# One block-attention and MLP kernel: the logits' sums, the residual's sums and their statistics cut into smaller steps, and the program orders of four engines set anew

## The diff under test

VectorE: the four row sums of the logits become four single fillers between the Newton steps and before the scaling. The scaling, r, the statistics and the aggregates go by halves of a group (two tiles each), with waits by halves. The sum of the exponentials comes before the second variance, the inverse follows two short steps behind it, and nmr moves behind the statistics. GpSimd: each step but the output runs one group earlier against the loop, and the scores stand ahead of u. ScalarE: the copy of the probabilities comes before the first logarithm, and the output's tile moves behind hidden layer 2 and two groups later in its order. TensorE keeps its order, written from another starting point. The rings of r, rstd and nmr are eight deep, and the loop has one turn more. Not shown: the indices of these rings and the doubled counts where whole groups are waited for.

```diff
-FIRST, LAST = -4, GROUPS + 4
+FIRST, LAST = -4, GROUPS + 5
...
+def wait_half(eng, sem, g, half):
+
+    eng.wait_ge(sem, 2 * g + half + 1)
...
-        r = [sb(f"r{i}", [P, TG, F]) for i in range(4)]
+        r = [sb(f"r{i}", [P, TG, F]) for i in range(RING)]
...
-                shifted_scores(n + 2)
+                shifted_scores(n + 3)
+                normalised(n - 4)
+                if n == -2:
+                    third_bias()
+                scores(n + 4)
                 if n == -1:
-                    third_bias()
-                normalised(n - 4)
-                if n == 0:
                     pool.wait_ge(b_loaded, 32)
-                residual(n)
-                scores(n + 3)
-                probabilities(n + 2)
+                residual(n + 1)
+                probabilities(n + 3)
...
-            def e_sums(g, tiles):
+            def e_sums(g, s):
                 if real(g):
                     wait_dma(dve, xe_loaded, g, 2)
-                    for s in tiles:
-                        last = V.tensor_tensor_reduce(out=e_junk[:, s, :], in0=xe[g % RING][:, s, :], in1=wa_ps,
-                                                      scale=1.0, scalar=0.0, op0=ALU.mult, op1=ALU.add,
-                                                      accum_out=e_ps[g % 2][:, s:s + 1])
-                    if TG - 1 in tiles:
-                        last.then_inc(e_summed, 1)
+                    tile = V.tensor_tensor_reduce(out=e_junk[:, s, :], in0=xe[g % RING][:, s, :], in1=wa_ps,
+                                                  scale=1.0, scalar=0.0, op0=ALU.mult, op1=ALU.add,
+                                                  accum_out=e_ps[g % 2][:, s:s + 1])
+                    if s == TG - 1:
+                        tile.then_inc(e_summed, 1)
...
-            def scaled_z(g):
+
+            def scaled_z(g, half):
                 if real(g):
                     wait(dve, rstd_made, g)
-                    for s in range(TG):
+                    for s in range(2 * half, 2 * half + 2):
                         last = V.scalar_tensor_tensor(z_ps[g % 3][:, s, :], z_ps[g % 3][:, s, :],
-                                                      rstd[g % 4][:, 0, s:s + 1], g_bc[:, :], op0=ALU.mult, op1=ALU.mult)
+                                                      rstd[g % RING][:, 0, s:s + 1], g_bc[:, :], op0=ALU.mult, op1=ALU.mult)
                     last.then_inc(t_made, 1)
 
-            def r_sum(g):
-                if real(g):
-                    wait(dve, t_made, g)
+            def r_sum(g, half):
+                if real(g):
+                    tiles = slice(2 * half, 2 * half + 2)
+                    wait_half(dve, t_made, g, half)
                     wait(dve, u_made, g)
-                    wait(dve, o_pool_made, g - 4)
-                    wait(dve, o_act_made, g - 4)
-                    V.tensor_tensor(r[g % 4][:, :, :], z_ps[g % 3][:, :, :], u[g % 4][:, :, :], ALU.add).then_inc(r_made, 1)
-
-            def statistics(g):
-                if real(g):
-                    wait(dve, r_made, g)
-                    for s in range(TG):
-                        last = V.bn_stats(stats[g % 2][:, s, :], r[g % 4][:, s, :])
+                    wait(dve, o_pool_made, g - RING)
+                    wait(dve, o_act_made, g - RING)
+                    V.tensor_tensor(r[g % RING][:, tiles, :], z_ps[g % 3][:, tiles, :], u[g % 4][:, tiles, :],
+                                    ALU.add).then_inc(r_made, 1)
+
+            def statistics(g, half):
+                if real(g):
+                    wait_half(dve, r_made, g, half)
+                    for s in range(2 * half, 2 * half + 2):
+                        last = V.bn_stats(stats[g % 2][:, s, :], r[g % RING][:, s, :])
                     last.then_inc(stats_made, 1)
 
-            def mean_variance(g):
-                if real(g):
-                    wait(dve, stats_made, g)
-                    for s in range(TG):
+            def mean_variance(g, half):
+                if real(g):
+                    wait_half(dve, stats_made, g, half)
+                    for s in range(2 * half, 2 * half + 2):
                         last = V.bn_aggr(stat_ps[(g + 1) % 2][:, 2 * (TG + s):2 * (TG + s) + 2], stats[g % 2][:, s, :])
                     last.then_inc(mv_made, 1)
 
             for n in range(FIRST, LAST):
+                exp_sums(n + 2)
+                second_variance(n - 2)
                 first_variance(n - 1)
-                second_variance(n - 2)
-                exp_sums(n + 2)
+                inverses(n + 2)
                 maxima(n + 3)
+                e_sums(n + 4, 0)
                 newton_1(n - 1)
-                inverses(n + 2)
+                e_sums(n + 4, 1)
                 newton_2(n - 1)
-                e_sums(n + 4, (0, 1))
+                e_sums(n + 4, 2)
                 newton_3(n - 1)
+                e_sums(n + 4, 3)
                 if n == 1:
                     dve.wait_ge(b_loaded, 32)
-                scaled_z(n - 1)
-                e_sums(n + 4, (2, 3))
-                r_sum(n - 1)
+                scaled_z(n - 1, 0)
+                scaled_z(n - 1, 1)
+                low_e(n + 4)
+                r_sum(n - 1, 0)
+                r_sum(n - 1, 1)
+                statistics(n - 1, 0)
+                leaky_e(n + 4)
+                statistics(n - 1, 1)
                 mean_times_rstd(n - 2)
-                low_e(n + 4)
-                statistics(n - 1)
-                leaky_e(n + 4)
-                mean_variance(n - 1)
+                mean_variance(n - 1, 0)
+                mean_variance(n - 1, 1)
...
+                sx_copy(n)
                 if n == -2:
                     act.wait_ge(ww1_done, 1)
                     S.activation(WW1[:, :], y2_ps[:, 0:F], ACT.Copy).then_inc(ww1_made, 1)
...
                     third_weights()
                 if n == -1:
                     third_bias()
-                hidden_2(n - 1)
-                sx_copy(n)
-                normalised(n - 4)
                 exponentials(n + 2)
                 squares(n - 1)
                 hidden_1(n)
+                prob_copy(n + 1)
                 first_log(n - 1)
-                prob_copy(n + 1)
                 second_log(n - 2)
                 root(n - 1)
+                hidden_2(n)
+                normalised(n - 5)
...
-            turn(2)
-            layer_1(1)
             for n in range(1, LAST):
+                turn(n + 1)
+                layer_1(n)
                 z_of_sx(n)
                 layer_2(n)
                 attend(n + 1)
                 z_of_y2(n)
-                turn(n + 2)
-                layer_1(n + 1)
```

More of the change, by code:

```diff
@@ L86, in program @@
         lnv, y0 = ([sb(f"{n}{i}", [P, 2, TG]) for i in range(2)] for n in ("lnv", "y0_"))
-        rstd = [sb(f"rstd{i}", [P, 2, TG]) for i in range(4)]
-        nmr = [sb(f"nmr{i}", [P, TG]) for i in range(4)]
+        rstd = [sb(f"rstd{i}", [P, 2, TG]) for i in range(RING)]
+        nmr = [sb(f"nmr{i}", [P, TG]) for i in range(RING)]
         u = [sb(f"u{i}", [P, TG, F]) for i in range(4)]
-        r = [sb(f"r{i}", [P, TG, F]) for i in range(4)]
+        r = [sb(f"r{i}", [P, TG, F]) for i in range(RING)]
         stats = [sb(f"stats{i}", [P, TG, 6]) for i in range(2)]
@@ L237, in normalised @@
                     for s in range(TG - 1):
-                        last = pool.tensor_scalar(o[g % RING][:, s, :], r[g % 4][:, s, :],
-                                                  rstd[(g + 1) % 4][:, 1, s:s + 1], nmr[g % 4][:, s:s + 1],
+                        last = pool.tensor_scalar(o[g % RING][:, s, :], r[g % RING][:, s, :],
+                                                  rstd[(g + 1) % RING][:, 1, s:s + 1], nmr[g % RING][:, s:s + 1],
                                                   op0=ALU.mult, op1=ALU.add)
@@ L342, in second_variance @@
                 if real(g):
-                    wait(dve, mv_made, g)
+                    wait(dve, mv_made, g, 2)
                     V.tensor_scalar(var2[g % 2][:, :], stat(g + 1, 1)[:, 1, :], EPS, None,
@@ L354, in newton_1 @@
                     wait(dve, var1_copied, min(g, GROUPS - 1))
-                    wait(dve, mv_made, g - 1)
+                    wait(dve, mv_made, g - 1, 2)
                     V.scalar_tensor_tensor(pair(half_ps[g % 2])[:, k, :], stat(g, 1)[:, k, :], EPS,
@@ L369, in newton_3 @@
                     wait(dve, corr_made, g)
-                    V.scalar_tensor_tensor(rstd[g % 4][:, k, :], pair(corr_ps[g % 2])[:, k, :], 1.5,
+                    V.scalar_tensor_tensor(rstd[g % RING][:, k, :], pair(corr_ps[g % 2])[:, k, :], 1.5,
                                            y0[g % 2][:, k, :], op0=ALU.add, op1=ALU.mult).then_inc(rstd_made, 1)
@@ L375, in mean_times_rstd @@
                     wait(dve, rstd_made, g + 1)
-                    V.scalar_tensor_tensor(nmr[g % 4][:, :], stat(g + 1, 0)[:, 1, :], -1.0, rstd[(g + 1) % 4][:, 1, :],
```

(12 more changed lines are left out.)

## The program it belongs to

```python
def leaky(x, a):
    return jnp.where(x >= 0, x, a * x)
Wh = h @ W                                   # h: (8, 2048, 128), W: (128, 128)
Whc = Wh.reshape(B, C, k, Fd)                # k = 64
e = leaky(jnp.squeeze(Whc @ a, -1), 0.2)
blocks = adj.reshape(B, C, k, C, k)[:, idx, :, idx, :]     # the 64x64 blocks on the diagonal
blocks = jnp.transpose(blocks, (1, 0, 2, 3))
scores = jax.nn.softmax(blocks * e[..., :, None], axis=-1)
out = jnp.einsum('bcij,bcjf->bcif', scores, Whc)
y = leaky(out @ W1 + b1, 0.01)
y = leaky(y @ W2 + b2, 0.01)
y = y @ W3 + b3
z = y + out
z = (z - mean(z)) / sqrt(var(z) + 1e-5) * ln_g + ln_b
x = _layernorm(x + z, axis=-1)
```

## Where the time went without the edit

| | |
|---|---|
| median of 3 runs | 199.11 us (198.85 to 199.28) |
| the profiled execution | 199.04 us, span in the trace 197.2 us |
| busy, share of the span | DVE 174.2 us (88%), PE 171.1 (87%), ACT 162.6 (82%), POOL 142.9 (72%) |
| chain that ended last, by engine | DVE 62%, issue 12%, POOL 10%, ACT 8%, the rest 8% |
| granted TensorE clock | 0.975 of full speed over the span |

### Profiler output for the unedited kernel

The page is one execution under the profiler, slowest core; times in us unless marked ns, Lnnn a source line. Parts: engine busy times, 40 slices in busy tenths (PEclk is TensorE's granted clock), DMA queues, the critical chain, the costliest instruction groups (busy, mean ns, idle before and its releaser), DMA issues.

```text
span 197.2 us, 4454 instructions
## 1 busy us (share of the span) xinstructions
PE 171.1 (87%) x1013; PEld 123.7 (63%) x1013; DVE 174.2 (88%) x1032; ACT 162.6 (82%) x587; POOL 142.9 (72%) x243
## 2 busy tenths in 40 slices
PE   2758999999999999999999999999999999999400
PEld 1325777667776667766776667766667667777200
DVE  1754589999999999999999999999999999987871
ACT  0624888999999999999999999999999999999621
POOL 4268646788888888888888888888888888876222
PEclk9999999999999999999999999999999999999955
DMA  4697766777798766666666665666631121121113
GB/s 122 149 239 207 200 190 173 222 179 216 199 257 230 199 178 173 171 177 174 170 167 173 186 183 157 178 173 188 174 105 55 53 60 46 31 81 58 55 53 106
DMA packets 70074, 30.11 MB, mean 153 GB/s; under 512 B 20000, under 2 KB 70048, under 8 KB 70048
## 3 DMA queue, kind: packets, MB, share of 16 engines
q1 hardware_dynamic: 68752, 29.44, 54.0%
q10 hardware_dynamic: 1296, 0.40, 1.0%
HBM read 21.43 MB, written 8.39 MB: 151 GB/s over the span
## 4 chain that ended last, share of the span: by engine, by line
DVE 62%; issue 12%; POOL 10%; ACT 8%; SPq 2%; DMA 2%; PE 2%; DVEq 1%; ACTq 0%; POOLq 0%
DVE z_ps L383 13%; DVE stats L399 11%; DVE e_junk L302 10%; DVE r L393 8%; DVE own_ps L406 5%; POOL o L238 4%; DVE own_ps L302 4%; ACT y L516 3%; ACT lnv L508 3%; DMA adj<-in_adj 2%; DVE own_ps L356 2%; DVE var L344 2%; DVE own_ps L363 2%; POOL u L230 1%; SPq L164 1%
## 5 line engine op out<-in xcount | busy, mean ns | idle before, releaser
L238 POOL TENSOR_SCALAR o<-r,rstd,nmr 128x128 f32<-128x128 f32 x96 | 41.9, 451 | 9.7 <-DVE nmr L376 9.7
L575 PEld LDWEIGHTS sx_ps<-pT,x 128*128 128x128 f32 x256 | 31.6, 191 | 18.1 <-issue 18.0
L600 PE MATMUL z_ps<-W3c,y 128*128 128x128 f32 x256 | 37.0, 288 | 6.1 <-ACT y L488 6.0
L230 POOL TENSOR_TENSOR u<-x,b_bc 128x512 f32<-128x512 f32 x32 | 40.9, 1277 | 0.0
L594 PEld LDWEIGHTS z_ps<-Wc,sx 128*128 128x128 f32 x256 | 33.6, 192 | 11.1 <-issue 10.3
L600 PEld LDWEIGHTS z_ps<-W3c,y 128*128 128x128 f32 x256 | 31.0, 191 | 12.7 <-ACT y L488 12.4
L383 DVE SCALAR_TENSOR_TENSOR z_ps<-z_ps,rstd,g_bc 128x128 f32<-128x128 f32 x128 | 36.3, 352 | 1.2
L211 POOL TENSOR_TENSOR prob<-prob,probinv 128x256 f32<-128x256 f32 x32 | 19.6, 613 | 24.0 <-DVE probinv L333 24.0
L302 DVE CUSTOM_DVE_ANT_0 e_junk<-xe,own_ps 128x128 f32<-128x128 f32 x128 | 33.5, 302 | 1.9 <-DMA xe<-in_x 1.9
L496 ACT ACTIVATE sq_junk<-z_ps 128x128 f32<-128x128 f32 x128 | 33.7, 278 | 1.6 <-PE z_ps L600 1.4
L575 PE MATMUL sx_ps<-pT,x 128*128 128x128 f32 x256 | 33.8, 275 | 0.9 <-ACT pT L469 0.9
(11 more groups left out here) (66 smaller groups left out, 251.0 us busy)
## 6 DMA issues: line engine op xcount, KB each, us to landing
xe<-in_x SPq DMA_DIRECT2D x64, 128.0 KB, 3.1
x<-in_x SPq DMA_DIRECT2D x32, 256.0 KB, 3.4
out<-o SPq DMA_DIRECT2D x32, 256.0 KB, 2.3
adj<-in_adj SPq DMA_DIRECT2D x64, 64.0 KB, 2.7
W_sb<-in_L_gnn_W ACTq DMA_DIRECT2D x3, 64.0 KB, 2.8
W_sb<-in_L_gnn_W SPq DMA_DIRECT2D x1, 64.0 KB, 2.4
b_bc<-in_L_gnn_b ACTq DMA_DIRECT2D x1, 64.0 KB, 3.7
b_bc<-in_L_gnn_ln_b ACTq DMA_DIRECT2D x1, 64.0 KB, 4.1
```

The lines of the kernel that those rows point to most:

```text
L230: pool.tensor_tensor(u[g % 4][:, :, :], xt[g % RING][:, :, :], each_tile(b_bc), ALU.add).then_inc(u_made, 1)
L238: last = pool.tensor_scalar(o[g % RING][:, s, :], r[g % 4][:, s, :], rstd[(g + 1) % 4][:, 1, s:s + 1], nmr[g % 4][:, s:s + 1], op0=ALU.mul ...
L575: last = T.matmul(sx_ps[:, s * P:(s + 1) * P], xt[g % RING][:, s, :], pT[g % 2][:, s, :, :].rearrange("p t i -> p (t i)"), start=True, sto ...
L600: last = T.matmul(z_ps[g % 3][:, s, :], y2[g % 2][:, s * P:(s + 1) * P], W3c[:, :], start=False, stop=s == TG - 1)
```

## Expected

The prediction took VectorE's own sequence to bound the kernel, with ScalarE as floor. A net -0.16 us a group over some 30 groups gave 199.1 - 4.8 + 0.8 (end) = 195.1 us, range 192.7 to 198.6.

## Timing with the edit

The edit saved 2.9% of the run time.

| | before | changed |
|---|---|---|
| median | 199.18 us (198.85 to 199.28, 4 runs) | 193.18 us (193.08 to 193.47, 4 runs) |
| ratio to before | | 0.9708, 95% interval 0.9693 to 0.9722 |
| span of the profiled execution | 197.2 us | 191.5 us |

The account below looks back on a forecast made before the run.

Parts of the forecast that it names:

- Step 1: Mid-kernel: VectorE is busy 39.75 of 40 us, a group takes 5.31 us, and only shortening VectorE's own sequence counts.
- Step 2: VectorE, last Newton step and the scaling that needs it: 0.25 us between starts against some 0.08, so 0.17 us lost.
- Step 3: VectorE, halves: one more instruction for r costs 0.12 us (at most 0.14), added waits 0.06, together 0.18 us a group.
- Step 4: VectorE, waits between dependent neighbours: 0.17 us for the last Newton pair, 0.17 for three shorter ones, -0.34 us a group.
- Step 5: Mid-kernel floor: ScalarE's own work fills 5.07 us, so the gain cannot pass 0.24 us a group, some 7 us.
- Step 6: End of the kernel: later output tiles pack four stores instead of two into the last 5 us, +0.8 us.
- The way to end slower: Halves cost 0.4 us a group instead of 0.18, the end's loss remains: about 200.5 us; chance of slower 0.08.

## Afterwards

### Why the prediction was right in its direction and range, and where its steps missed

The prediction was 195.1 us (192.7 to 198.6), with 0.87 for faster; the measured time is 193.18 us, so the range held and the time came out 1.9 us under the likeliest case. That its -4.8 us for the middle of the kernel stand so near to the measured -5.2 us is in part luck: it took too little off VectorE's own sequence, and a limit that it had put down to the wrong cause took back most of what came beyond that (steps 3 to 5).

**The main cause.** VectorE's own sequence set the time before, with dependent instructions next to each other. Its waits did not show as idle time, since VectorE counted as busy in 39.75 of 40 us; they showed in the distances between starts. Moving one row sum of the logits to between the last Newton step and the scaling, in the kernel before and nothing else, took it from 199.4 to 193.8 us and a group from 5.27 to 5.08 us. With only VectorE's part of the change the kernel took 191.7 us; with only the other engines' part, 203.3 us. No more was to be had mid-kernel, as at 5.09 us a group a round trip between ScalarE and TensorE takes over (step 5).

**Step 1, VectorE sets the time mid-kernel: right,** by the moved sum, which changes VectorE's order alone, and by the two parts run apart. One stretch of it is shared: ScalarE makes the second logarithm and the root from VectorE's variance, and before, the root ended at 104.81 us and Newton step one started at 104.85, just when VectorE's maxima let it. The moved sum lies outside that stretch.

**Step 2, the dependent pair costs 0.17 us: right.** The scaling started 0.25 us after the last Newton step, which it needs and which itself took 0.21; with a row sum in between, the sum starts 0.08 us after the Newton step and the scaling 0.20 us after the sum. The Trainium skill, VectorE: DVE Perf Modes, section "The DRAIN you can't avoid", says that an instruction has to wait until the pipeline of the one before is empty, and that a semaphore after each adds nothing in a chain of copies; it adds that one that isn't held starts earlier. The last is what this trace shows: independent short neighbours start 0.07 to 0.08 us apart, though each is recorded with 0.14 to 0.20. That a wait adds nothing it does not show: the dependent scaling starts 0.04 us after the end of the Newton step, so this wait between neighbours costs 0.17 us, and the measurement decides.

**Step 3, the halves and their waits cost 0.18 us a group: missed, this is the term that was mis-sized.** r in one instruction took 0.64 us to the next start before, in two halves 0.67 (102.75 to 103.42), so 0.03 us more. Against the changed kernel with whole groups, where r took 0.61 us, it is 0.06. No start in VectorE's timeline comes late by the added waits; on the contrary, with whole groups VectorE's own sequence is 0.11 us longer. The bound of 0.14 us set two different operations against each other, the scaling in four instructions and r in one, and nearly all of it was taken. By the Trainium skill, Vector Engine (DVE) Microarchitecture Reference, section 5.2, an instruction costs about 75 ns beside its elements; the second half of r cost less here, 30 to 60 ns.

**Step 4, the waits between dependent neighbours that go are worth 0.34 us a group: right, but more than the waits went.** VectorE's own sequence went from 5.31 to some 4.85 us, 0.46 less. Beside the pair of step 2 the prediction had three shorter waits, for 0.17 us together. VectorE's timeline before has them: the aggregates (L406) wait for the statistics, the second variance (L344) for the aggregates, and Newton step two (L363) for Newton step one, and each starts 0.03 to 0.04 us after the end of the step that it needs, though another short step stands in between:

```profile
103.58 0.14 DVE L316 TENSOR_TENSOR e_lk<-own_ps,e_low 128x4 f32<-128x4 f32 x1
103.69 0.39 DVE L406 BATCH_NORM_AGGREGATE own_ps<-stats 128x2 f32<-128x6 f32 x4
103.99 0.13 DVE L339 COPY own_ps<-var 128x4 f32<-128x4 f32 x1
104.12 0.16 DVE L344 TENSOR_SCALAR var<-own_ps 128x4 f32<-128x4 f32 x1
...
104.92 0.17 DVE L333 RECIPROCAL probinv<-probsum 128x4 f32<-128x4 f32 x1
105.05 0.17 DVE L363 SCALAR_TENSOR_TENSOR own_ps<-own_ps,y 128x8 f32<-128x8 f32 x1
```

The steps directly ahead of these (L316, the copy L339, the inverse L333) took 0.11, 0.13 and 0.13 us to the next start and take 0.06, 0.06 and 0.08 in the changed kernel; the last Newton step fell from 0.25 to 0.07. That is 0.35 us less in all. Another 0.07 us was not a wait for data: the four row sums took 0.83 us instead of 0.90, since a row sum took 0.24 to 0.25 us to the next start behind another row sum and 0.20 to 0.21 us with a short step ahead of it. Some 0.07 us more came in small pieces over the reductions and short steps; why is open. So -0.16 us a group was forecast for VectorE's own sequence, and -0.46 came: 0.15 us by the price of step 3 and 0.14 us by what was not foreseen.

**Step 5, the gain cannot pass 0.24 us a group because of ScalarE: the number was right, the reason was not.** A group fell by 0.22 us in the stretch shown and by 0.18 us on the mean (152.83 to 147.63 us over 29 groups, the last without logits' sums), and VectorE now waits 0.24 us a group. But ScalarE is not full, before or after: it was busy for 37.51 of 40 us before, so idle for 0.33 us a group and not 0.24, and for 38.27 in the changed kernel. With its output tile, 0.4 us a group, given to GpSimd a group stayed at 5.08 us and ScalarE waited 0.25 us for z. What holds 5.09 us is a round trip: hidden layer 2 on ScalarE starts at 100.79, z on TensorE at 101.53, the squares on ScalarE at 102.73, and ScalarE's work behind them leads to the next hidden layer 2 at 105.88 (0.74 + 1.20 + 3.15 = 5.09 us). The output tile stood in the shadow of TensorE's z. One of the two copies of the transposed probabilities (0.38 us of ScalarE) left out of the round trip brought a group to 4.98 us and the kernel to 190.1 us; there TensorE's own sequence holds it, and ScalarE waits 0.45 us for TensorE. Had TensorE been full at 5.09 us, a group would have stayed there. So 0.24 of VectorE's 0.46 us are hidden behind the round trip.

**Step 6, the end loses 0.8 us: right, a little small.** The tail behind the last scaling grew from 8.86 to 9.88 us. ScalarE's last four tiles come in a row (185.17 us, four in 1.63 us), and four stores go out in 2.3 us from 185.72 us. The loss is all in the last store: it lands 4.0 us after its issue, where the last one of the kernel before took 2.7 us from its issue at 194.5 to the end, and the issue itself comes 0.3 us sooner after the last scaling. With the old order of ScalarE and GpSimd the tail was 8.66 us and the last store took 2.8 us, as with ScalarE's tile given to GpSimd (tail 9.08 us); with only the other engines' part of the change it took 3.8 us (tail 9.94 us). The late tile alone was not put to a run, so that it and not another move of ScalarE and GpSimd bunches the stores is read from the traces.

**What the prediction did not have: the head, -1.06 us.** The inverse of the sums now stands ahead of the maxima. Before, the inverse waited behind maxima that waited for GpSimd's scores:

```profile
13.54 0.42 DVE L327 TENSOR_REDUCE probsum<-prob 128x4 f32<-128x256 f32 x1 [0.36 <-ACT prob L462]
16.42 0.42 DVE L321 TENSOR_REDUCE smax<-score 128x4 f32<-128x256 f32 x1 [2.47 <-POOL score L218]
16.76 0.17 DVE L333 RECIPROCAL probinv<-probsum 128x4 f32<-128x4 f32 x1
```

That is VectorE's timeline of the kernel before; in the changed kernel the same inverse follows its sum at once:

```profile
13.52 0.41 DVE L331 TENSOR_REDUCE probsum<-prob 128x4 f32<-128x256 f32 x1
13.96 0.18 DVE L337 RECIPROCAL probinv<-probsum 128x4 f32<-128x4 f32 x1
16.07 0.42 DVE L325 TENSOR_REDUCE smax<-score 128x4 f32<-128x256 f32 x1 [1.93 <-POOL score L223]
```

It comes 2.8 us earlier, and the first scaling 1.06 us earlier. With VectorE's part of the change alone the first scaling came at 25.32 us, so the head's gain is VectorE's; in whole groups it came at 25.33 us, and with one moved sum alone at 26.53 us, so it is neither the halves nor that filler. That it is the inverse's place and not another of its moves is read from the trace and was not tried alone.

**The way to end slower** that was named, halves that cost 0.4 us a group, did not come; by its own terms (0.06 us a group net over 30 groups, and 0.8 us at the end) it would have given 201.7 us and not the 200.5 that was stated.

**The rest of the change.** The halves bring nothing mid-kernel: in whole groups a group took the same 5.09 us, with VectorE waiting 0.13 us instead of 0.24. They bring 0.45 us in the last two groups, where the logits' sums have run out. The new orders of ScalarE and GpSimd bring nothing beside VectorE's new sequence and cost 1.2 us in the tail; beside the old one they cost 4 us in all, with ScalarE waiting 0.35 us for the shifted scores. Which of their moves does that was not taken apart.

### What to carry to other kernels

Where an engine counts as busy throughout, read its timeline by distances between starts: a short step whose reader comes next costs its whole duration (0.25 us here, against 0.08 with another step behind it), and one independent instruction moved in between can be the whole gain (5.6 us here, for one line). Then ask which limit stands next before making more fillers, and tell a full engine from a round trip: work that is done while the other engine's answer is under way can be taken away without any gain (0.4 us here), while the same amount inside the loop counts. And look at the end before putting output off: here ScalarE's tiles, put off by two groups, came due in a bunch, and the tail grew by 1.0 us.

### What the runs showed of the hardware

- A row sum of 128 columns with accumulator read took 0.24 to 0.25 us to the next start behind another one and 0.20 to 0.21 us behind a short step or the scaling; four sums placed singly took 0.83 us instead of 0.90.
- Short VectorE steps on 4 to 8 columns are recorded with 0.14 to 0.20 us and took 0.06 to 0.09 us each to the next start when the next one does not need them; one that needs the step ahead of it started 0.03 to 0.04 us after that one's end.
- Cutting a 512-column sum of two tensors into two of 256 cost 0.03 us against the kernel before and 0.06 us against the changed kernel with whole groups.
- TensorE is shown as busy in 40.00 of 40 us in kernels with 5.09 us a group, and the same sequence ran at 4.98 us when ScalarE was quicker: the busy share hid 0.1 us a group of waiting. The wait did show on its weight loads, 4.7 us over 24 groups.
- Four stores of 256 KB issued within 2.3 us at the end: the last landed 4.0 us after its issue, where the last one took 2.7 to 2.8 us with the stores further apart.
